# Token work of a scan kernel moved from VectorE to TensorE, ScalarE and GpSimd, and its convolution taps placed apart

**Profile.** One profiled execution on the slowest core, in us unless ns is written; L12 is line 12 of the kernel. 1 busy time (PEld: TensorE's weight loads), 2 busy tenths in 40 slices (PEclk: granted clock), 3 DMA queues, 4 the chain that ended last, 5 costly groups with the idle time before them and its releaser, 6 DMA issues. The chain is left out here.

```text
span 4211.9 us, 51816 instructions
## 1 busy us (share of the span) xinstructions
PE 2985.6 (71%) x10140; PEld 1784.6 (42%) x10140; DVE 3551.4 (84%) x4564; ACT 2247.6 (53%) x4393; POOL 3294.3 (78%) x2008
## 2 busy tenths in 40 slices
PE   2677777677777777777777777777777773445987
PEld 1344444344444444444444444444444441334775
DVE  2699899989899999999999899999999995886566
ACT  0556565556555555555555555555565651113765
POOL 4588888888888888888888888888888984663376
PEclk8798999998989898989898889898989987556999
DMA  1233434333333333334343333333333334524898
GB/s 56 95 139 117 143 116 143 116 136 123 136 123 136 123 136 121 138 118 141 116 143 116 135 124 135 124 136 120 139 118 136 122 128 142 201 93 151 256 333 292
DMA packets 234141, 591.66 MB, mean 140 GB/s; under 512 B 21569, under 2 KB 147282, under 8 KB 233682
## 3 DMA queue, kind: packets, MB, share of 16 engines
q1 hardware_dynamic: 215890, 540.58, 36.4%
q0 software_dynamic: 18048, 49.31, 3.6%
HBM read 518.45 MB, written 104.77 MB: 148 GB/s over the span
## 5 line engine op out<-in xcount | busy, mean ns | idle before, releaser
L947 POOL TENSOR_TENSOR pr<-hs,grp 128x742 f32<-128x742 f32 x1024 | 1823.7, 1792 | 493.5 <-DVE hs L800 481.6
L430 PE MATMUL y_ps<-pr,ident 128*128 128x371 f32 x4096 | 1617.6, 527 | 676.0 <-POOL pr L947 358.2
L800 DVE TENSOR_TENSOR_SCAN hs<-da,dbx 128x744 f32<-128x744 f32 x1024 | 1721.2, 1697 | 143.5 <-ACT da L592 51.9
L592 ACT ACTIVATE da<-dt,neg_a 128x370 f32<-128x370 f32 x2048 | 1083.0, 561 | 881.4 <-DVE hs L800 877.4
L430 PEld LDWEIGHTS y_ps<-pr,ident 128*128 128x128 f32 x4096 | 815.8, 209 | 1368.9 <-POOL pr L947 571.8
L937 POOL TENSOR_TENSOR dbx<-dtx,grp 128x742 f32<-128x742 f32 x512 | 890.2, 1739 | 6.9 <-DVE dtx L772 6.9
L401 PE MATMUL misc<-u_t,w_in 128*128 128x371 f32 x1024 | 456.6, 576 | 166.6 <-ACT sz L525 121.5
L783 DVE TENSOR_TENSOR dbx<-dtx,b_ps 128x742 f32<-128x742 f32 x512 | 464.4, 907 | 15.0 <-DVE s_tok L814 9.2
L602 ACT ACTIVATE b_ps<-grp 128x371 f32<-128x371 f32 x512 | 242.4, 473 | 292.4 <-DVE dbx L783 246.5
L401 PEld LDWEIGHTS misc<-u_t,w_in 128*128 128x128 f32 x1024 | 221.6, 226 | 368.6 <-ACT sz L525 150.9
L1647 POOL DMA_INDIRECT h_all<-y_dram,taken x188 | 186.3, 991 | 173.9 <-SPq L1263 107.1
(11 more groups left out here) (147 smaller groups left out, 3345.1 us busy)
## 6 DMA issues: line engine op xcount, KB each, us to landing
grp<-rows_dram SPq DMA_DIRECT2D x512, 742.0 KB, 3.9
x_dram<-in_zeros SPq DMA_DIRECT2D x15, 2176.0 KB, 12.1
h_all<-x_dram SPq DMA_DIRECT2D x84, 384.0 KB
y_dram<-h_all SPq DMA_DIRECT2D x84, 384.0 KB
w_all<-in_experts SPq DMA_DIRECT2D x8, 2048.0 KB, 20.7
h_all<-h_dram SPq DMA_DIRECT2D x46, 128.0 KB
out<-h_all SPq DMA_DIRECT2D x46, 128.0 KB
h_all<-h_dram SPq DMA_DIRECT2D x3, 1536.0 KB, 6.8
```

The costliest lines, as they stand in the source:

```text
L430: mm = nc.tensor.matmul(y_ps[:, m, 0:L], ident[:, :], pr[s % NP][:, m, 0:L], start=(n == 0), stop=(n == NS - 1))
L592: a = nc.scalar.activation(da[s % NA][:, m * LP + 1:m * LP + L], dt_[d][:, MC * p + m, 1 - d:L - d], ACT.Exp, scale=neg_a[d][:, MC * p + m ...
L800: nc.vector.tensor_tensor_scan(o, a, b, 0.0, ALU.mult, ALU.add).then_inc(h_done, 1)
L947: nc.gpsimd.tensor_tensor(pr[s % NP][:, :, 0:L], hs[s % NH][:, :, d:d + L], grp[g % NG][:, s % 2, None, :].to_broadcast([128, MC, L]), ALU ...
```

**Timings so far.**

| quantity | value |
| --- | --- |
| median time of 3 runs | 4212.93 us (4210.79 to 4213.82) |
| the profiled execution's own time | 4213.67 us |
| span of the profile | 4211.9 us |
| granted TensorE clock, mean, of full speed | 0.873 |
| DVE busy | 3551.4 us (84%) |
| POOL busy | 3294.3 us (78%) |
| PE busy | 2985.6 us (71%) |
| ACT busy | 2247.6 us (53%) |
| line 825, DVE, weights the output tokens, 96 times | 175.9 us, mean 1884 ns |
| line 814 of DVE, adds the residual, 128x512 (500 to 3000 us) | 666 ns each |

**Computes.**

```python
h = relu(windows(x) @ W.T + b) * scale + shift        # tokens, per batch
r = layernorm(h)
def one_direction(r):                                 # forward; backward on the flipped sequence
    xc, z = split(rmsnorm(r) @ inproj.T)              # 512 + 512 channels
    xc = silu(causal_conv(xc, 4 taps))
    dt, Bm, Cm = ...                                  # from xc
    for t: state = exp(dt * A) * state + dt * xc * Bm # 16 states for each channel
           y = (state * Cm).sum() + xc * Dp
    hidden = (y * silu(z)) @ outproj.T
    return rmsnorm(hidden + r) * normf
h = h + one_direction(r) + flip(one_direction(flip(r)))
```

**Modification.** The residual goes into the output projection as a matmul with the identity. ACT copies the result out of PSUM, scales it by the inverse root mean square, normalises the new tokens (two forms of three operations, with scale and bias) and copies the tokens of the batch in one operation. POOL multiplies with the norm's weights, adds to the sum, and forms the biases of the normalising. The token layer's scale is written back to PSUM, and the shift is added from there. The three taps of a convolution chunk stand at three places in a DVE step: ahead of `drive`, between `drive` and `scan`, and behind `scan`. The shared semaphore that told that `misc` is free is replaced by the semaphores of the instructions that read it last. The diff, cut:

```diff
-T_GATE, T_SILU, T_RES, T_SQ, T_POW, T_ACC, T_MOVE = 2, 8, [10, 13], 14, 15, 16, 17
+T_GATE, T_SILU, T_EVAC, T_POW, T_SCALE, T_WEIGHT, T_ACC, T_MOVE = 2, 8, [10, 13], 14, 15, 16, 17, 18
...
-T_TAKE, T_TOKV, T_TOKQ, T_NORM = [21, 23], 23, 24, 25
+T_TAKE, T_SHIFT, T_TOKV, T_TOKQ, T_NORM = [21, 23], [22, 24], 24, 25, 26
...
+                out = misc[0:n, (j % 2) * D:(j % 2) * D + D]
+                if j == 0 and d == 0:
+                    pe.wait_ge(moved, batch(u, 2, 2))
+                nc.tensor.matmul(out, ident[0:n, 0:n], r_cur[0:n, j, :], start=True, stop=False)
                 for m in range(EC):
-                    mm = nc.tensor.matmul(misc[0:n, (j % 2) * D:(j % 2) * D + D], y2[:, m, t0:t0 + n],
-                                          w_out[d][:, m, :], start=(m == 0), stop=(m == EC - 1))
...
+            def take_out(u, g):
+
+                got(u, f"out{g}")
+                if g == 0:
+
+                    if later(due := cnt(u, 2, -2)):
+                        act.wait_ge(acc_p, due)
+                    nc.scalar.activation(s_tok[:, 0:2, :].rearrange("p a n -> p (a n)"), misc[:, :], ACT.Copy).then_inc(s_done, 1)
+                else:
+                    n = TT[2][1]
+                    nc.scalar.activation(s_tok[0:n, 2, :], misc[0:n, 0:D], ACT.Copy).then_inc(s_done, 1)
+
+            def scale_out(u):
+
+                act.wait_ge(q_done, cnt(u, 1, 1))
+                for j, (t0, n) in enumerate(TT):
+                    a = nc.scalar.activation(s_tok[0:n, j, :], s_tok[0:n, j, :], ACT.Copy, scale=rms[0:n, j:j + 1])
+                a.then_inc(scaled, 1)
+
+            def move_tokens(u):
+
+                q = batch(u, 1)
+                act.wait_ge(moved, q * 2 + 1)
+                if u[1]:
+                    got(u, "out1")
+                    act.wait_ge(acc_p, cnt(u, 2, -2))
+                nc.scalar.activation(hr_cur[:, :, :, :].rearrange("p a j n -> p (a j n)"),
+                                     hr_new[:, :, :, :].rearrange("p a j n -> p (a j n)"), ACT.Copy).then_inc(moved, 1)
+
+            def normalise(u, q):
+
+                act.wait_ge(tok_q, q * 2 + 2)
+                for a, (x, of) in enumerate(((r_new, moved), (u_tok, u_done))):
+                    for j, (t0, n) in enumerate(TT):
+                        r = nc.scalar.activation(x[0:n, j, :], h_new[0:n, j, :], ACT.Identity, scale=scales[0:n, a, j:j + 1],
+                                                 bias=shifts[0:n, a, j:j + 1])
+                    r.then_inc(of, 1)
...
+                if u[1] % 2 == 0 and step == T_NORM:
+                    normalise(u, batch(u, 1, 1))
...
+                    for g in range(2):
+                        if before and step == T_EVAC[g]:
+                            take_out(u, g)
+                    if before and step == T_EVAC[1]:
                         squares(u)
+                    if before and step == T_SCALE:
+                        scale_out(u)
+                    if own and u[1] % 2 == 0 and step == T_MOVE:
+                        move_tokens(u)
...
             def take_tokens(u, q, j):
 
+                got(u, f"tok{j}")
+                nc.vector.scalar_tensor_tensor(token_rows(j), token_rows(j), 0.0, to_rows(tok_scale, j), ALU.max, ALU.mult).then_inc(tok_v, 1)
+
+            def shift_tokens(u, q, j):
+
+                dve.wait_ge(tok_v, q * 13 + (1 + 2 * j))
                 if j == 0:
-                    got(u, "tok0")
 
                     if later(due := q * 2):
                         dve.wait_ge(moved, due)
-                    nc.vector.scalar_tensor_tensor(h_new[:, 0:2, :], rows2(misc[:, :]), 0.0, tok_scale.rearrange("p (a n) -> p a n", a=1).to_broadcast([128, 2, D]),
-                                                   ALU.max, ALU.mult).then_inc(free, 1)
-                else:
-                    got(u, "tok1")
-                    n = TT[2][1]
-                    nc.vector.scalar_tensor_tensor(h_new[0:n, 2, :], misc[0:n, 0:D], 0.0, tok_scale[0:n, :],
-                                                   ALU.max, ALU.mult).then_inc(free, 1)
+                h = h_new[:, 0:2, :] if j == 0 else h_new[0:TT[2][1], 2, :]
+                nc.vector.tensor_tensor(h, token_rows(j), to_rows(tok_shift, j), ALU.add).then_inc(tok_v, 1)
 
             def tokens(u, q):
-                n = TT[2][1]
-                dve.wait_ge(free, uses(u, "tok0") + 1)
-                nc.vector.tensor_tensor(h_new[:, 0:2, :], h_new[:, 0:2, :], tok_shift.rearrange("p (a n) -> p a n", a=1).to_broadcast([128, 2, D]),
-                                        ALU.add).then_inc(tok_v, 1)
-                dve.wait_ge(free, uses(u, "tok1") + 1)
-                nc.vector.tensor_tensor(h_new[0:n, 2, :], h_new[0:n, 2, :], tok_shift[0:n, :], ALU.add).then_inc(tok_v, 1)
                 for j, (t0, n) in enumerate(TT):
-                    dve.wait_ge(tok_v, q * 10 + (1 if j < 2 else 2))
+                    dve.wait_ge(tok_v, q * 13 + (2 if j < 2 else 4))
                     nc.vector.bn_stats(bn[0:n, j, :], h_new[0:n, j, :]).then_inc(tok_v, 1)
-                dve.wait_ge(tok_v, q * 10 + 5)
+                dve.wait_ge(tok_v, q * 13 + 7)
                 dve.sem_inc(stats_go, 1)
                 for j, (t0, n) in enumerate(TT):
                     nc.vector.bn_aggr(mv[0:n, j, :], bn[0:n, j, :]).then_inc(tok_v, 1)
 
 
-                dve.wait_ge(tok_v, q * 10 + 8)
+                dve.wait_ge(tok_v, q * 13 + 10)
                 nc.vector.tensor_scalar(norm_x[:, 0, :], mv[:, :, 1], 1.0, EPS, ALU.mult, ALU.add).then_inc(tok_v, 1)
                 nc.vector.tensor_scalar(norm_x[:, 1, :], mv[:, :, 1], 1.0 + EPS, EPS * EPS, ALU.mult, ALU.add).then_inc(tok_v, 1)
-
-            def normalise(u, q):
...
-            def move_tokens(u):
...
-            def convolve(u, m):
+                nc.vector.tensor_scalar(minus_mean[:, :], mv[:, :, 0], -1.0, None, ALU.mult).then_inc(tok_v, 1)
+
+            def convolve(u, m, k):
 
                 p, d = after(u), (u[1] + 1) % 2
-                dve.wait_ge(xa_done, cnt(p, EC, m + 1))
-                for k in range(TAPS - 1):
-                    if k:
-                        dve.wait_ge(conv, cnt(p, 3 * EC, 3 * m + k))
-                    s = TAPS - 1 - k
-                    out, of = ((s, L), (0, L - s)) if d == 0 else ((0, L - s), (s, L))
-                    x = xc[d][:, m, out[0]:out[1]]
-                    a = nc.vector.scalar_tensor_tensor(x, misc[:, of[0]:of[1]], vec[d][:, m, k:k + 1], x, ALU.mult, ALU.add)
-                    a.then_inc(conv, 1)
-                dve.wait_ge(conv, cnt(p, 3 * EC, 3 * m + 3))
-                dve.sem_inc(free, 1)
+                if k == 0:
+                    dve.wait_ge(xa_done, cnt(p, EC, m + 1))
+                else:
+                    dve.wait_ge(conv, cnt(p, 3 * EC, 3 * m + k))
+                s = TAPS - 1 - k
+                out, of = ((s, L), (0, L - s)) if d == 0 else ((0, L - s), (s, L))
+                x = xc[d][:, m, out[0]:out[1]]
+                nc.vector.scalar_tensor_tensor(x, misc[:, of[0]:of[1]], vec[d][:, m, k:k + 1], x, ALU.mult, ALU.add).then_inc(conv, 1)
...
-            def residual(u, g):
...
-            def accumulate(u):
...
             def prepare(u, step):
-                for m in range(EC):
-                    if step == F_X[m] + 1:
-                        convolve(u, m)
                 if u[1] % 2 == 0:
                     q = batch(u, 1, 1)
                     for j in range(2):
                         if step == T_TAKE[j]:
                             take_tokens(u, q, j)
+                        if step == T_SHIFT[j]:
+                            shift_tokens(u, q, j)
                     if step == T_TOKV:
                         tokens(u, q)
-                    if step == T_NORM:
-                        normalise(u, q)
                 if step == T_BIG_V:
                     log1p_big(u)
                 if step == T_SMALL:
@@ -856,28 +890,30 @@
                 if step == T_DTX:
                     form_dtx(u)
 
+            def taps(u, step, k):
+                for m in range(EC):
+                    if step == F_X[m] + 1:
+                        convolve(u, m, k)
+
             def unit(u, before=True, own=True, nxt=True):
-                for step in range(SS if own else T_ACC + 1):
+                for step in range(SS if own else T_GATE + 1):
                     if before and step == T_GATE:
                         gate(after(u, -1), 1)
                     if own and step == T_GATE + NS:
                         gate(u, 0)
+                    if nxt:
+                        taps(u, step, 0)
                     at_u, s = at(u, step + 1)
                     if s % 2 == 0 and (own if at_u == u else nxt):
                         drive(at_u, s)
+                    if nxt:
+                        taps(u, step, 1)
                     if own:
                         scan(u, step)
-                    for g in range(2):
```

(172 more changed lines are left out.)

**Forecast.** VectorE and GpSimd were taken to limit the scan in turns. POOL's 8 us plus the taps' 8.4 to 11 minus 15.7 of relief gave 0.7 to 3.3 us a pair, 11 to 53 over 16 batches: 4240 us, range 4140 to 4310.

**Outcome.** The kernel now needs 2.6% more time.

The changed kernel takes 4319.9 us (4317.56 to 4321.45, 4 runs) against 4212.65 us before (4 runs): 1.0255 times as long, 95% interval 1.0237 to 1.0272. It is 107 us slower.

A forecast was written before the change was run, and what follows sets the result against it.

The forecast's parts named there:

- relief of VectorE: POOL's waits behind DVE's output weighting, token copy and normalising: moving these off DVE gets back at most 15.7 us a pair.
- POOL's new work: On POOL, weighting and summing 768 elements a row: 7.2 us a pair, about 1 for shifts; counted in full, 8 us.
- a first tap ahead of drive and scan: In DVE's convolution steps: stands still 1.7 us for ACT's copy of x, less 0.3 us won by spreading.
- the price of the taps: DVE's late first taps: 1.4 us in each of four steps of a unit, 8.4 to 11 us a pair.
- one step hidden: One step of four behind POOL's backlog from the unit before: taps cost 8.4 us a pair; none hidden, 11.
- The way to the other side: POOL's backlog covers most late taps, only 3 us a pair paid: 4.7 us won, about 4140 us; faster 0.36.

**Why the prediction was wrong in its size.**

**The main cause.** The kernel became 107 us slower because the first tap of each convolution chunk was moved ahead of the other DVE work of its step. With the taps put back behind the scan and all else of the change kept it took 4018 us, 302 us less than the changed kernel and 191 us less than the kernel before; with the taps alone spread in the kernel before it took 4514 us, 305 us more. The other parts of the change are a gain of 191 to 194 us.

**The direction came out right, and the mechanism held for two of four chunks.** The forecast was a small loss, 4240 us: relief of VectorE pays, POOL's new work costs, and a first tap ahead of drive and scan waits for ACT's copy of x, which stands behind decays that begin when the scan before has ended. The third and fourth chunk wait 1.71 us, as the forecast said (1.7). With the copy put ahead of the decays in ACT's program these waits fell to 0.69 us, though both instructions were the same. The Trainium skill says on the page PSUM — Partial Sum Buffer, section Engine vs sequencer instructions, that ACT, VectorE and GpSimd take their queues strictly in order; this trace agrees. In the first and second chunk it was PE's projection that the copy waited for, and not the decays.

**The term that failed: the price of the taps.** It was taken as 1.4 us in each of four steps with one step hidden, 8.4 us a pair of units, at most 11. Measured are 302 us over 15.5 pairs, 19.5 us a pair.

- The second chunk was priced like the third. It waits 3.7 to 4.6 us. Its projection stands in PE's program behind the first sums of the new unit; these wait until the gate, an operation of DVE, has read the old ones; and the gate stands behind the last tap of the first chunk. Delaying the first chunk so delays the second again: PE stood idle for 4.23 us in one such place, and ran its projection in 2.21 us instead of 1.41, at a granted clock of 0.66. With PE's projections put ahead of the sums the wait fell to 1.71 us and the kernel to 4256 us; with ACT's copies ahead of the decays as well, the kernel took 4160 us.
- The first chunk was priced at 1.4 us too, or at nothing where POOL's backlog hid it. It waits 2.0 to 3.4 us, for PE's projection; no run took apart what makes that late.
- Nothing stayed hidden over a whole unit. DVE's waits ahead of first taps are 10.2 us a unit in the changed kernel and 0.6 with the taps put back, and POOL's idle time is 15.4 us a unit against 5.6, with 93.6 and 93.5 us of other POOL time. So 9.6 us of waits came out as 9.8 us of POOL's idle time. That a wait of DVE here is paid in POOL's idle time, as the forecast had it, was right.

**The other term was mis-sized too, the other way.** The relief was put at 15.7 us a pair, less 8 us of new POOL work: 7.7 us net. Measured are 191 us over 15.5 pairs, 12.3 us. POOL's idle time fell by 10.1 us a unit, 20 us a pair. In the traces of one pair, before and with the taps put back, the idle time behind the operations that were moved fell by 15.9 us, from 17.1 to 1.2, close to the forecast; the rest came in and right behind the convolution steps, where it fell from 13.2 to 9.2 us. I take it that a POOL held up less also enters these steps with more products waiting, which no run took apart. Its new work came to 3.2 us a unit, 6.4 a pair. With one of its two operations left out, the multiplication with the norm's weights at 1.8 us a unit, the kernel took 55 us less; so that work counts in full, as forecast.

**Luck kept the miss small.** The taps were priced 8.5 to 11.1 us a pair too low and the net gain of the rest 4.6 us a pair too low, and the two errors have opposite signs. With the measured 12.3 us and its own price of the taps the forecast would have been a gain of 1.3 to 3.9 us a pair, so the sum had the right direction only with both of its terms off.

**The way to the other side** that the prediction named, POOL's backlog covering most of the late taps, did not come about: over whole units it covered none of them.

**What to carry to other kernels.**

An operation that is split to fill gaps must not be placed where its first piece can't be ready: look up what releases that piece, and what that releaser itself waits for in its own program. Price each instance by its own chain, since one late piece can delay the producer of the next through an engine that seemed to have no part in it. Two parts of a change that act on different stretches of a unit can be measured apart; here a gain of 191 us was buried under a loss of 302.

**What was not expected of the hardware.**

Some small operations were long while POOL was busy. The rows of DVE after show three operations on 3 elements a row (lines 801 to 803), and the row of POOL beside the second of them:

```profile
1102.76 0.31 DVE L797 BATCH_NORM_AGGREGATE mv<-bn 128x2 f32<-128x6 f32 x3 [0.16 <-DVE bn L793]
1103.10 0.61 DVE L801 TENSOR_SCALAR norm_x<-mv 128x3 f32<-128x3 f32 x1
1103.63 1.80 DVE L802 TENSOR_SCALAR norm_x<-mv 128x3 f32<-128x3 f32 x1
1105.34 0.15 DVE L803 TENSOR_SCALAR minus_mean<-mv 128x3 f32<-128x3 f32 x1
...
1103.65 1.75 POOL L977 TENSOR_TENSOR dbx<-dtx,grp 128x742 f32<-128x742 f32 x1
```

The one at 1103.63 takes 1.80 us and ends within 0.03 us of POOL's operation; its group took 160 ns on the mean in the kernel before and 752 ns after. POOL's power of 6 elements a row took 2652 ns on the mean, 1352 before. And an operation of DVE that the change left as it was, the sum of the large logarithms on 1484 elements a row (line 760 before, 825 after), rose from 1992 to 2785 ns. The Trainium skill says on the page SBUF — State Buffer, section SBUF: two separate sides, that a VectorE operation with two inputs in SBUF, or in a mode that uses two ports, and a GpSimd operation that reads SBUF share a pair of ports: the one that starts first holds it for its whole length, and the other waits. This fits the old weighting of 256 elements, which took 1884 ns while POOL was busy, where a sum of 512 took 692 while POOL stood idle. No run took the sharing apart, so the link is argued and not shown.
